# Attention residual: PSUM copy by ScalarE and an accumulating DMA in place of VectorE's add

## Chip, cores and metric

One core of a Trainium2 chip runs the whole program. The metric is device time in microseconds, the median of a few runs. Before the change it is 1727.7 us (three runs: 1727.92, 1726.23, 1727.70).

## What is computed

One adaLN block over x of 8 x 1024 rows with 512 channels: an RWKV-style attention with a residual, then a feed-forward part. The reference, cut to the lines that matter here:

```python
h = _layernorm(x, axis=-1) * (1 + ca) + sa
x = x + ga * _L0_attn_ref(h, ...)          # the residual that the change is about
h = _layernorm(x, axis=-1) * (1 + cb) + sb
x = x + gb * _L0_ffn_ref(h, ...)

# in _L0_attn_ref: xk, xv, xr mix each row with the row before it, per channel
k = jnp.einsum('btc,dc->btd', xk, Wk)
v = jnp.einsum('btc,dc->btd', xv, Wv)
sr = jax.nn.sigmoid(jnp.einsum('btc,dc->btd', xr, Wr))
rwkv = sr * _wkv(w, time_first, k, v)       # a scan over time with a running maximum
return jnp.einsum('btc,dc->btd', rwkv, Wo)
```

All data are float32. The feed-forward part comes after attention, reads the rows that attention stored in the output tensor, and is not touched.

## The kernel before

Attention works through 16 steps of 512 rows (two per batch element), each as four tiles of 128 rows. It is a software pipeline written out by hand: each engine has a function `batch(b, first, last)` with two loops `h` = 0 and 1, and a loop `s` works on three steps at once. Below, a loop with h = 0 is called even, one with h = 1 odd. In loop `s`:

- Step `s+1` is prepared: TensorE transposes its normalised rows into two PSUM banks called `misc` (L508), ScalarE modulates them out of there into `hT` (L327), ScalarE and VectorE form the three mixes (ScalarE L345, VectorE L710), the first two of which are split into a high and a low part (`mix_hi`, ScalarE L355; `mix_lo`, VectorE L717).
- Step `s` goes through the recurrence in two units `u` and `u+1` of 256 channels each: projections k, v and r on TensorE (L526 to L528 in three matmuls on high and low parts for k and v, L531 for r), their copies out of PSUM by ScalarE (L365 for k and v, L374 and L375 for r), VectorE's running maximum (L737) and the key less this maximum (L741), ScalarE's state weights (L385 to L393) and output weights (L402 to L410), VectorE's scans for denominator and numerator (L748, L760), the output products, a logarithm and an exponential on ScalarE (L414, L419), and the output itself (L799).
- Step `s-1` is finished: TensorE multiplies its output with the gated weights `wo_ga` (L549) into the same two `misc` banks, VectorE adds x to it (L814, function `residual`, two tiles in the middle of the loop and two at its end) and SP stores the 512 rows.

The `misc` banks are shared: whoever writes a bank next waits for `res_ready`, which counts tiles whose residual has left PSUM, or for `hT_ready`. The transposes for step `s+1` wait so at the start of loop `s`:

```python
elif old:
    pe.wait_ge(res_ready, s * 4 - 9 + c)
```

where `s` is the step that is transposed. So the first of them waits for the third tile of the loop before, the second for the fourth. The third and fourth tile of `out_project` wait for `res_ready` of the first and second.

Each engine runs its list in order, with no planner: an instruction that waits holds up all behind it on its engine. SP's list has, per loop, the load of the gate row (even loops), the load of x for two steps ahead once the transposes are done, and then the residual's transfers: x of step `s-1` into `xres`, once the last store is done, and the store of `xres`, once all four tiles are added. POOL does nothing in attention but fill an identity matrix and a constant.

After the last loop come two matmul groups for the modulation of the feed-forward part, then the last step's four output tiles one by one. The feed-forward part begins when the last store has landed; its first loads read those rows.

Of the kernel before, what the change touches and what calls it, by code (L numbers as in the profile page):

```python
# [21 lines left out]
ALU = mybir.AluOpType  # L22
ACT = mybir.ActivationFunctionType
# [6 lines left out]
B, T, C = 8, 1024, 512  # L30
CT = C // P
ST = 512
TT_ = ST // P
STEPS = B * T // ST
# [11 lines left out]
def attention(nc, io, per, scratch, out):  # L46
# [6 lines left out]
    with ExitStack() as ctx:  # L53
# [3 lines left out]
        def sem(name):  # L57
            return ctx.enter_context(nc.semaphore(name))

        xin = sb("xin", [P, 2, TT_, C])  # L60
        xres = sb("xres", [P, TT_, C])
# [25 lines left out]
        misc = ctx.enter_context(nc.psum_tensor("misc", [P, 2, ST], F32))  # L87
# [55 lines left out]
        wt_odd = sem("wt_odd")  # L143

        x_loaded = [sem("x_loaded0"), sem("x_loaded1")]
        xres_loaded = sem("xres_loaded")
        gate_loaded = sem("gate_loaded")
        out_stored = sem("out_stored")
        mod_ready = sem("mod_ready")
        bn_ready = sem("bn_ready")  # L150
        mv_ready = sem("mv_ready")
# [43 lines left out]

        x_rows = io["x"].rearrange("(s t p) c -> s p t c", t=TT_, p=P)
        out_rows = out.rearrange("(s t p) c -> s p t c", t=TT_, p=P)
        block = ctx.enter_context(nc.Block())

        def over_batches(eng, batch):  # L200

            batch(0, first=True, last=False)
            with eng.Fori(1, B - 1) as b:
                batch(b, first=False, last=False)
            batch(B - 1, first=False, last=True)

        @block.sync
        def _(sp):
            def load_x(b, h):
                s = b * 2 + h  # L210
                sp.dma_start(xin[:, h], x_rows[bass.ds(s, 1)].rearrange("o p t c -> (o p) t c")
                             ).then_inc(x_loaded[h], 16)

            def load_gate(b):
                sp.dma_start(gate[:], scratch["gates"][0, bass.ds(b, 1), :].to_broadcast([P, C])
                             ).then_inc(gate_loaded, 16)

            def residual(step, wait_stored):

                if wait_stored:  # L220
                    sp.wait_ge(out_stored, step * 16)
                sp.dma_start(xres[:], x_rows[bass.ds(step, 1)].rearrange("o p t c -> (o p) t c")
                             ).then_inc(xres_loaded, 16)
                sp.wait_ge(res_ready, step * 4 + 4)
                sp.dma_start(out_rows[bass.ds(step, 1)].rearrange("o p t c -> (o p) t c"), xres[:]
                             ).then_inc(out_stored, 16)

            sp.dma_start(c_in, io["c"]).then_inc(c_loaded, 16)
            for i, name in enumerate(("mix_k", "mix_v", "mix_r", "decay", "first")):
                sp.dma_start(chan_rows[i * CT:(i + 1) * CT, :], io[name].rearrange("(c p) -> c p", p=P)  # L230
                             ).then_inc(chan_loaded, 16)
            wmod_rows = io["wmod"].rearrange("(k p) n -> p k n", p=P)
            for m, name in enumerate(("Wk", "Wv", "Wr", "Wo")):
                if m == 2:
                    load_x(0, 0)
                    sp.dma_start(wmod1, wmod_rows[:, :, 0:2 * C]).then_inc(wmod1_loaded, 16)
                sp.dma_start(w_raw[m], io[name].rearrange("(t p) c -> p t c", p=P)).then_inc(w_loaded[m], 16)
            load_x(0, 1)
            sp.dma_start(wmod_ga, wmod_rows[:, :, 2 * C:3 * C]).then_inc(wmod_ga_loaded, 16)
            sp.dma_start(wmod_gb[:], wmod_rows[:, :, 5 * C:6 * C]).then_inc(wmod_gb_loaded, 16)  # L240

            sp.wait_ge(xnT_in_psum, 4)
            load_x(1, 0)

            def batch(b, first, left):

                for h in range(2):
                    s = b * 2 + h
                    if first and h == 1:
                        sp.wait_ge(gate_rows_ready, 1)  # L250
                        sp.dma_start(scratch["gates"].rearrange("g b c -> b g c"), gate_rows).then_inc(gates_stored, 16)
                        sp.wait_ge(gates_stored, 16)
                        load_gate(b)
                    if not first and h == 0:

                        sp.wait_ge(wo_ready, b * 4)
                        load_gate(b)
                    if left > h:

                        sp.wait_ge(xnT_in_psum, s * 4 + 8)  # L260
                        load_x(b + 1 + h, 1 - h)
                    if left == 0 and h == 0:

                        sp.wait_ge(xnT_in_psum, STEPS * 4)
                        sp.dma_start(wmod2.rearrange("p k q c -> p k (q c)"), wmod_rows[:, :, 3 * C:5 * C]
                                     ).then_inc(wmod2_loaded, 16)
                    if not (first and h == 0):
                        residual(s - 1, not first)

            batch(0, True, 2)  # L270
            with sp.Fori(1, B - 2) as b:
                batch(b, False, 2)
            batch(B - 2, False, 1)
            batch(B - 1, False, 0)

            step = STEPS - 1
            sp.wait_ge(out_stored, step * 16)
            sp.dma_start(xres[:], x_rows[step]).then_inc(xres_loaded, 16)
            for t in range(TT_):
                sp.wait_ge(res_ready, step * 4 + t + 1)  # L280
                sp.dma_start(out_rows[step, :, t], xres[:, t]).then_inc(out_stored, 16)
            sp.wait_ge(out_stored, (step + TT_) * 16)

        @block.gpsimd
        def _(pool):
            pool.memset(per["ident"][:], 0.0).then_inc(ident_zero, 1)
            pool.memset(per["eps"][:], EPS).then_inc(eps_ready, 1)

            pool.wait_ge(ident_zero, 1)
            pool.affine_select(out=per["ident"][:], in_=per["ident"][:], compare_op=ALU.not_equal, fill=1.0, base=0,  # L290
                               pattern=[[-1, P]], channel_multiplier=1).then_inc(ident_ready, 1)

        @block.scalar
        def _(act):
# [53 lines left out]
            def mix_leading(s, m, old):  # L348

                if old:  # L350

                    act.wait_ge(in_psum[m], s * 2)
                for k in range(0, CT, 2):
                    act.wait_ge(mixsum_ready, s * 12 + 4 * m + k + 2)
                    nc.scalar.activation(mix_hi[:, m, k:k + 2], mix[m][:, k:k + 2], ACT.Copy).then_inc(mixhi_ready, 1)  # L355
# [39 lines left out]
            def output_weights(u, p, old):  # L395
# [13 lines left out]
                act.wait_ge(gb_arg, u * 2 + 2)  # L409
                nc.scalar.activation(gb[:], gb[:], ACT.Exp, scale=-1.0).then_inc(gb_ready, 1)  # L410

            def log_den(u):
                act.wait_ge(full_den_ready, u + 1)
                nc.scalar.activation(ga[:], ga[:], ACT.Ln).then_inc(log_ready, 1)  # L414
# [35 lines left out]
            def batch(b, first, last):  # L450
                for h in range(2):
                    s = b * 2 + h
# [22 lines left out]
                    output_weights(u + 1, 1, True)  # L475
                    if ahead:
                        mix_leading(s + 1, 1, True)
                    if not last:
                        rstd_of(s + 2)
                    evacuate_r(u + 1, True)  # L480
# [7 lines left out]
                    if ahead:  # L488
                        state_weights(u + 2, 0)
                        evacuate_kv(u + 2, 0, 1, True)  # L490
                        output_weights(u + 2, 0, True)
            over_batches(act, batch)
            for q in range(2):
                act.wait_ge(mod2_rows_in_psum, q + 1)
                nc.scalar.activation(mod2_rows[:, q], proj[0][0:B, q], ACT.Copy).then_inc(mod2_rows_ready, 1)

        @block.tensor
        def _(pe):
# [165 lines left out]
        def _(dve):  # L664
# [141 lines left out]
                    nc.vector.tensor_tensor(wo_ga[:, c], per["wT"][:, MO - SPLIT, c], gate[:], ALU.mult  # L806
                                            ).then_inc(wo_ready, 1)

            def residual(step, ts):

                for t in ts:
                    dve.wait_ge(o_in_psum, step * 4 + t + 1)
                    dve.wait_ge(xres_loaded, step * 16 + 16)
                    nc.vector.tensor_tensor(xres[:, t], misc[:, t % 2], xres[:, t], ALU.add).then_inc(res_ready, 1)  # L814

            def transposed_weights(m):
                if m < SPLIT:
                    for c in range(CT):
# [71 lines left out]
            def batch(b, first, last):  # L890
                for h in range(2):
# [39 lines left out]
                    numerator_states(u + 1, 1)  # L931
                    if ahead:
                        add_shifted(s + 1, 1, range(CT))
                    if behind:
                        residual(s - 1, range(0, 2))
                    if ahead:
                        mix_rest(s + 1, 1, (0, 2))
                    if not last:
# [12 lines left out]
                    if ahead:  # L951
                        running_max(u + 2, 0)
                    output(u + 1, 1, 1, h, s, not first)
                    if behind:
                        residual(s - 1, range(2, 4))
                    else:
                        gates()
            over_batches(dve, batch)
            dve.wait_ge(mod2_in_psum, 1)
            modulation_rows(mod2_ps, SCALE2, mod2_ready)  # L960
            residual(STEPS - 1, range(TT_))


def ffn(nc, io, per, out):
# [436 lines left out]
```

## Time and profile before

| What | us |
|---|---|
| median of 3 runs | 1727.7 |
| slowest run | 1727.92 |
| profiled execution, span | 1727.9 |
| TensorE busy | 1606.3 (93%) |
| VectorE busy | 1180.7 (68%) |
| ScalarE busy | 1001.4 (58%) |
| POOL busy | 8.0 |
| end of the last residual add, start of the feed-forward part's loads | 987.1, 989.5 |

The page gives no time of its own for the profiled execution but its span, from the first to the last instruction, and this equals the slowest of the three runs. Busy shares are over the whole span, and attention takes the first 57% of it; so shares have to be read by stretch. A timeline row has the start, the length, the engine, the line, the operation, what is written from what, and in square brackets how long the engine sat idle before it and who ended that. Instructions of one engine overlap a little at their ends, so lengths add up to slightly more than the time they take.

### The profile page before, as it was taken

What the parts mean: (1) busy time and instruction counts of PE and PEld (TensorE: products, weight loads), DVE (VectorE), ACT (ScalarE), POOL (GpSimd) and SP (SyncE); (2) the same over time, 40 slices, a digit from 0 to 9 for tenths busy, and PEclk for the clock granted to TensorE, in tenths of its full rate; (3) what the DMA queues carried; (4) which work ended last, traced back from release to release, by engine and by line L of the source; (5) the groups of instructions that cost most, each with busy time, mean ns of one, the idle gap of its engine ahead of it and who ended that gap; (6) DMA issues with size and microseconds to landing.
All of it is one profiled execution on the core that took longest, in us unless ns stands there. A gap on an engine that the chain in (4) does not pass through costs nothing. (4 is left out here: it accounts for less than half of the span.)

```text
span 1727.9 us, 17469 instructions
## 1 busy us (share of the span) xinstructions
PE 1606.3 (93%) x6085; PEld 1119.3 (65%) x6085; DVE 1180.7 (68%) x1473; ACT 1001.4 (58%) x1379; POOL 8.0 (0%) x11
## 2 busy tenths in 40 slices
PE   5989999989999999999998769999999999999997
PEld 3645565555555555555555258888888888888886
DVE  4899999999999999999999464323232323232335
ACT  4787888888888888888886274222222222222221
POOL 0000000000000000000000010000000000000000
PEclk9999999999999999999999989999999999999999
DMA  7001211122012101221021230101010101010212
GB/s 268 25 7 49 79 73 31 49 73 79 24 49 79 73 30 49 73 79 49 0 104 49 93 127 25 49 0 50 1 49 0 50 1 49 0 49 0 86 49 98
DMA packets 48279, 93.63 MB, mean 54 GB/s; under 512 B 3893, under 2 KB 3913, under 8 KB 48225
## 3 DMA queue, kind: packets, MB, share of 16 engines
q1 hardware_dynamic: 48224, 92.88, 15.3%
q8 instruction: 37, 0.61, 0.1%
q14 instruction: 18, 0.14, 0.0%
HBM read 71.87 MB, written 21.00 MB: 54 GB/s over the span
## 5 line engine op out<-in xcount | busy, mean ns | idle before, releaser
L1095 ACT ACTIVATE h_raw<-up 128x512 f32<-128x512 f32 x128 | 76.5, 598 | 469.8 <-PE up L1187 469.1
L1256 DVE TENSOR_TENSOR h_lo<-h_raw,h_hi 128x512 fp32r<-128x512 f32 x128 | 88.4, 692 | 242.5 <-ACT h_hi L1100 242.5
L526 PE MATMUL proj<-mix_hi,wT_hi 128*128 128x512 f32 x512 | 217.4, 425 | 37.1 <-DVE mix_lo L717 37.1
L549 PE MATMUL misc<-wo_ga,yT 128*128 128x512 f32 x512 | 230.6, 604 | 19.0 <-DVE wo_ga L806 17.9
L1266 DVE TENSOR_TENSOR y<-down,y 128x512 f32<-128x512 f32 x128 | 88.3, 691 | 211.3 <-PE down L1205 211.3
L531 PE MATMUL proj<-whole,wT 128*128 128x512 f32 x512 | 227.8, 598 | 3.9 <-DVE whole L710 3.9
L527 PE MATMUL proj<-mix_lo,wT_hi 128*128 128x512 f32 x512 | 206.8, 404 | 0.0
L528 PE MATMUL proj<-mix_hi,wT_lo 128*128 128x512 f32 x512 | 206.7, 404 | 0.0
L1185 PE MATMUL up<-xT_hi,w_hi 128*128 128x512 f32 x512 | 200.4, 391 | 5.5 <-issue 3.9
L1203 PE MATMUL down<-w_hi,h_hi 128*128 128x512 f32 x512 | 199.3, 389 | 0.9 <-ACT h_raw L1127 0.9
L1187 PE MATMUL up<-xT_hi,w_lo 128*128 128x512 f32 x512 | 199.8, 390 | 0.0
L1186 PE MATMUL up<-xT_lo,w_hi 128*128 128x512 f32 x512 | 199.7, 390 | 0.0
L1205 PE MATMUL down<-w_hi,h_lo 128*128 128x512 f32 x512 | 199.2, 389 | 0.0
L1204 PE MATMUL down<-w_lo,h_hi 128*128 128x512 f32 x512 | 199.2, 389 | 0.0
L549 PEld LDWEIGHTS misc<-wo_ga,yT 128*128 128x128 f32 x512 | 97.6, 193 | 142.3 <-issue 129.4
L531 PEld LDWEIGHTS proj<-whole,wT 128*128 128x128 f32 x512 | 98.1, 192 | 116.0 <-issue 108.8
L526 PEld LDWEIGHTS proj<-mix_hi,wT_hi 128*128 128x128 f32 x512 | 99.2, 194 | 74.8 <-DVE mix_lo L717 27.9
L710 DVE SCALAR_TENSOR_TENSOR whole<-hT,one_less_mix,whole 128x512 f32<-128x512 f32 x192 | 134.9, 746 | 3.9 <-ACT whole L345 3.8
L345 ACT ACTIVATE whole<-hT,chan 128x512 f32<-128x512 f32 x192 | 124.0, 712 | 2.8 <-DVE mix_lo L717 2.8
L527 PEld LDWEIGHTS proj<-mix_lo,wT_hi 128*128 128x128 f32 x512 | 99.2, 194 | 25.1 <-issue 3.6
L528 PEld LDWEIGHTS proj<-mix_hi,wT_lo 128*128 128x128 f32 x512 | 98.8, 193 | 24.3
L1185 PEld LDWEIGHTS up<-xT_hi,w_hi 128*128 128x128 f32 x512 | 96.3, 188 | 27.2 <-issue 4.3
(125 smaller groups left out, 2421.8 us busy)
## 6 DMA issues: line engine op xcount, KB each, us to landing
xin<-in_x SPq DMA_DIRECT2D x16, 1024.0 KB, 5.3
xres<-in_x SPq DMA_DIRECT2D x16, 1024.0 KB, 7.3
ffn_wraw<-in_w SPq DMA_DIRECT2D x16, 1024.0 KB, 5.5
out<-xres SPq DMA_DIRECT2D x15, 1024.0 KB, 4.7
x<-out SPq DMA_DIRECT2D x4, 1024.0 KB, 7.8
out<-y SPq DMA_DIRECT2D x16, 256.0 KB, 2.0
y<-out SPq DMA_DIRECT2D x3, 1024.0 KB, 12.1
whole<-in_wmod SPq DMA_DIRECT2D x1, 2048.0 KB, 14.5
```

The costliest lines, as they stand in the source:

```text
L526: nc.tensor.matmul(proj[m][:, i], hi, mix_hi[:, m, c], start=(c == 0), stop=False)
L527: nc.tensor.matmul(proj[m][:, i], hi, mix_lo[:, m, c], start=False, stop=False)
L528: last = nc.tensor.matmul(proj[m][:, i], lo, mix_hi[:, m, c], start=False, stop=(c == CT - 1))
L531: last = nc.tensor.matmul(proj[m][:, i], per["wT"][:, m - SPLIT, c, d * P:(d + 1) * P], mix[m][:, c], start=(c == 0), stop=(c == CT - 1))
L549: last = nc.tensor.matmul(misc[:, t % 2], yT[:, h, c, t * P:(t + 1) * P], wo_ga[:, c], start=(c == 0), stop=(c == CT - 1))
L710: nc.vector.scalar_tensor_tensor(out=mix[m][:, c], in0=hT[:, c, 0:ST], scalar=per["one_less_mix"][:, m, c:c + 1], in1=mix[m][:, c], op0=AL ...
L1185: nc.tensor.matmul(up[:, f], hi, xT_hi[:, c, ts], start=(c == 0), stop=False)
L1186: nc.tensor.matmul(up[:, f], hi, xT_lo[:, c, ts], start=False, stop=False)
L1187: last = nc.tensor.matmul(up[:, f], lo, xT_hi[:, c, ts], start=False, stop=(c == CT - 1))
L1203: nc.tensor.matmul(down[:, t], hi, w2_hi[:, q, f], start=(f == 0), stop=False)
L1204: nc.tensor.matmul(down[:, t], hi, w2_lo[:, q, f], start=False, stop=False)
L1205: last = nc.tensor.matmul(down[:, t], lo, w2_hi[:, q, f], start=False, stop=(f == FT - 1))
```

## The change

SP copies x of a step straight from the input to the output rows in DRAM. ScalarE copies each output tile from PSUM into `xres`, in two places of its list: tiles 0 and 1 behind the second `mix_hi` and ahead of `rstd_of` and `evacuate_r`, tiles 2 and 3 at the end of the loop behind the output weights of the next unit. POOL then issues DMAs that add two tiles of `xres` to the output rows. `res_ready` now counts ScalarE's copies. VectorE's adds are gone; its other work and TensorE's list stay as they are.

```diff
-            def residual(step, wait_stored):
-                if wait_stored:
-                    sp.wait_ge(out_stored, step * 16)
-                sp.dma_start(xres[:], x_rows[bass.ds(step, 1)].rearrange("o p t c -> (o p) t c")
-                             ).then_inc(xres_loaded, 16)
-                sp.wait_ge(res_ready, step * 4 + 4)
-                sp.dma_start(out_rows[bass.ds(step, 1)].rearrange("o p t c -> (o p) t c"), xres[:]
-                             ).then_inc(out_stored, 16)
+            def residual(step, half, second):
+                if second:
+                    sp.wait_ge(out_stored[1], step * 16)
+                sp.dma_start(out_tokens[bass.ds(step, 1)], x_tokens[bass.ds(step, 1)]).then_inc(x_copied[half], 16)
...
+            def add_to_out(step, pair, half):                     # POOL
+                pool.wait_ge(x_copied[half], pair * 16 + 16)
+                for t in range(0, TT_, 2):
+                    pool.wait_ge(res_ready, step * 4 + t + 2)
+                    pool.dma_start(out_rows[bass.ds(step, 1), :, t:t + 2].rearrange("o p t c -> (o p) t c"),
+                                   xres[:, t:t + 2], accum_op=ALU.add).then_inc(out_stored[t // 2], 16)
...
+            for t in range(TT_):                                  # POOL, last step
+                pool.wait_ge(res_ready, step * 4 + t + 1)
+                pool.dma_start(out_rows[step, :, t], xres[:, t], accum_op=ALU.add).then_inc(out_stored[t // 2], 16)
...
+            def attended(step, ts):                               # ScalarE
+                for t in ts:
+                    act.wait_ge(o_in_psum, step * 4 + t + 1)
+                    if t % 2 == 0:
+                        act.wait_ge(out_stored[t // 2], step * 16)
+                    nc.scalar.activation(xres[:, t], misc[:, t % 2], ACT.Copy).then_inc(res_ready, 1)
...
                         mix_leading(s + 1, 1, True)
+                    if behind:
+                        attended(s - 1, range(0, 2))
                     if not last:
                         rstd_of(s + 2)
                     evacuate_r(u + 1, True)
...
                         output_weights(u + 2, 0, True)
+                    if behind:
+                        attended(s - 1, range(2, 4))
...
-            def residual(step, ts):                               # VectorE
-                for t in ts:
-                    dve.wait_ge(o_in_psum, step * 4 + t + 1)
-                    dve.wait_ge(xres_loaded, step * 16 + 16)
-                    nc.vector.tensor_tensor(xres[:, t], misc[:, t % 2], xres[:, t], ALU.add).then_inc(res_ready, 1)
```

## Rows read from the trace of the kernel before

**Rows 1.** Even, odd loop: length, busy PE, PEld, DVE, ACT, POOL, PEclk, DMA.

```profile
531.40:588.03 56.63, 53.12 (x180) 31.95 (x178) 55.23 (x66) 48.27 (x65) 0.00 (x0) 1.00 0.15 56
588.03:646.16 58.13, 52.55 (x176) 31.48 (x176) 57.59 (x69) 48.39 (x65) 0.00 (x0) 1.00 0.16 59
```

**Rows 2.** Groups of instructions, 300 to 870 us (busy, mean ns | idle before, releaser).

```profile
L748 DVE TENSOR_TENSOR_SCAN state<-state_bufs,state 128x512 f32<-128x512 f32 x38 | 46.7, 1271 | 6.9 <-ACT state_bufs L393 6.9
...
L814 DVE TENSOR_TENSOR xres<-misc,xres 128x512 f32<-128x512 f32 x40 | 25.6, 682 | 0.0
```

**Rows 3.** One line: a plain ScalarE copy of a PSUM bank (ns min/median/max).

```profile
L302 ACT ACTIVATE wT<-proj x4: 577/588/597, 36.5 to 44.5; 128x512 f32<-128x512 f32 x4
```

**Rows 4.** Timeline of VectorE around the second pair and the boundary.

```profile
579.44 1.28 DVE L814 TENSOR_TENSOR xres<-misc,xres 128x512 f32<-128x512 f32 x2
...
582.91 2.46 DVE L748 TENSOR_TENSOR_SCAN state<-state_bufs,state 128x512 f32<-128x512 f32 x2 [0.32 <-ACT state_bufs L393]
...
597.86 2.45 DVE L737 TENSOR_TENSOR_SCAN state<-w,state,k_bufs 128x512 f32<-128x512 f32 x2
```

**Rows 5.** Timeline of ScalarE behind the boundary.

```profile
588.03 1.43 ACT L327 ACTIVATE hT<-misc,mod 128x512 f32<-128x512 f32 x2
...
595.62 1.06 ACT L414 ACTIVATE out_weights<-out_weights 128x1024 f32<-128x1024 f32 x1 [2.02 <-DVE out_weights L783]
596.59 1.01 ACT L365 ACTIVATE k_bufs<-proj 128x1024 f32<-128x1024 f32 x1
```

**Rows 6.** Timeline of TensorE in the even loop and behind the boundary.

```profile
538.97 7.03 PE L531 MATMUL proj<-whole,wT 128*128 128x512 f32 x16
...
555.66 0.49 PE L526 MATMUL proj<-mix_hi,wT_hi 128*128 128x512 f32 x1 [2.80 <-DVE mix_lo L717]
...
580.69 1.04 PE L508 MATMUL misc<-ident,xin 128*128 128x128 f32 x8
...
588.85 1.32 PE L508 MATMUL misc<-ident,xin 128*128 128x128 f32 x8 [1.52 <-ACT hT L327]
```

**Rows 7.** Timeline of VectorE around the first pair, both loops.

```profile
560.45 1.28 DVE L814 TENSOR_TENSOR xres<-misc,xres 128x512 f32<-128x512 f32 x2
...
567.47 0.75 DVE L710 SCALAR_TENSOR_TENSOR whole<-hT,one_less_mix,whole 128x512 f32<-128x512 f32 x1
...
625.60 0.75 DVE L710 SCALAR_TENSOR_TENSOR whole<-hT,one_less_mix,whole 128x512 f32<-128x512 f32 x1
```

**Rows 8.** Timeline of ScalarE around the first pair, both loops.

```profile
552.04 2.54 ACT L345 ACTIVATE whole<-hT,chan 128x512 f32<-128x512 f32 x4
...
559.25 1.06 ACT L355 ACTIVATE mix_hi<-whole 128x1024 fp32r<-128x1024 f32 x1 [0.30 <-DVE whole L710]
560.57 1.06 ACT L355 ACTIVATE mix_hi<-whole 128x1024 fp32r<-128x1024 f32 x1 [0.27 <-DVE whole L710]
...
565.78 2.55 ACT L345 ACTIVATE whole<-hT,chan 128x512 f32<-128x512 f32 x4
...
624.03 2.55 ACT L345 ACTIVATE whole<-hT,chan 128x512 f32<-128x512 f32 x4
```

**Rows 9.** Busy time by stretch of 1 us around two TensorE gaps (columns as rows 1).

```profile
670.00:671.00 1.00, 0.57 (x1) 0.50 (x2) 1.00 (x2) 1.00 (x2) 0.00 (x0) 0.51 0.00 0
...
673.00:674.00 1.00, 1.00 (x5) 0.78 (x5) 1.00 (x3) 0.70 (x1) 0.00 (x0) 0.78 0.00 0
946.00:947.00 1.00, 0.00 (x0) 0.00 (x0) 1.00 (x3) 1.00 (x2) 0.00 (x0) 0.75 0.00 0
```

**Rows 10.** Timeline of VectorE at the end of attention.

```profile
978.47 1.29 DVE L814 TENSOR_TENSOR xres<-misc,xres 128x512 f32<-128x512 f32 x2 [6.49 <-DMA xres<-in_x]
...
986.39 0.69 DVE L814 TENSOR_TENSOR xres<-misc,xres 128x512 f32<-128x512 f32 x1 [2.74 <-PE misc L549]
```

**Rows 11.** DMA issues (count, KB each, median us from issue to landing).

```profile
out<-xres SPq DMA_DIRECT2D x4, 256.0 KB, 2.0
...
y<-out SPq DMA_DIRECT2D x3, 1024.0 KB, 12.1
```

More of the change, by code:

```diff
@@ L145, in attention @@
         x_loaded = [sem("x_loaded0"), sem("x_loaded1")]
-        xres_loaded = sem("xres_loaded")
+        x_copied = [sem("x_copied0"), sem("x_copied1")]
         gate_loaded = sem("gate_loaded")
-        out_stored = sem("out_stored")
+        out_stored = [sem("out_stored0"), sem("out_stored1")]
         mod_ready = sem("mod_ready")
@@ L197, in attention @@
         out_rows = out.rearrange("(s t p) c -> s p t c", t=TT_, p=P)
+        x_tokens = io["x"].rearrange("(s n) c -> s n c", n=ST)
+        out_tokens = out.rearrange("(s n) c -> s n c", n=ST)
         block = ctx.enter_context(nc.Block())
@@ L267, in batch @@
                     if not (first and h == 0):
-                        residual(s - 1, not first)
+                        residual(s - 1, 1 - h, not first)
             batch(0, True, 2)
@@ L274, in _ @@
             batch(B - 1, False, 0)
[L276 to L282, printed above, removed]
+            residual(STEPS - 1, 1, True)
         @block.gpsimd
@@ L291, in _ @@
                                pattern=[[-1, P]], channel_multiplier=1).then_inc(ident_ready, 1)
+            def add_to_out(step, pair, half):
[4 more added lines that the diff above has]
+                                   xres[:, t:t + 2], accum_op=ALU.add).then_inc(out_stored[t // 2], 16)
+            with pool.Fori(0, B - 1) as pair:
+                for half in range(2):
+                    add_to_out(pair * 2 + half, pair, half)
+            add_to_out(STEPS - 2, B - 1, 0)
+            step = STEPS - 1
+            pool.wait_ge(x_copied[1], B * 16)
+            for t in range(TT_):
+                pool.wait_ge(res_ready, step * 4 + t + 1)
+                pool.dma_start(out_rows[step, :, t], xres[:, t], accum_op=ALU.add).then_inc(out_stored[t // 2], 16)
+            for half in range(2):
+                pool.wait_ge(out_stored[half], (step + 2) * 16)
         @block.scalar
@@ L495, in _ @@
                 nc.scalar.activation(mod2_rows[:, q], proj[0][0:B, q], ACT.Copy).then_inc(mod2_rows_ready, 1)
+            attended(STEPS - 1, range(TT_))
         @block.tensor
@@ L933, in batch @@
                         add_shifted(s + 1, 1, range(CT))
-                    if behind:
-                        residual(s - 1, range(0, 2))
                     if ahead:
@@ L953, in batch @@
                     output(u + 1, 1, 1, h, s, not first)
-                    if behind:
-                        residual(s - 1, range(2, 4))
-                    else:
+                    if not behind:
                         gates()
@@ L960, in _ @@
             modulation_rows(mod2_ps, SCALE2, mod2_ready)
-            residual(STEPS - 1, range(TT_))
 def ffn(nc, io, per, out):
```

## The prediction

> **What bounds the kernel now.** I read the page's head first. VectorE is busy for 1180.7 us, 68% of the span, which looks like no bound, but the busy time has to be taken by stage. In two consecutive loops of the attention part, 56.63 and 58.13 us long, VectorE is busy for 55.23 and 57.59 us, TensorE for 53.12 and 52.55, ScalarE for 48.27 and 48.39 [rows 1]. By shares, VectorE is the bound there. The tempting sum follows: the change takes the residual add off VectorE, 0.682 us apiece by the grouped lines and 64 of them [rows 2], some 0.62 us of pitch each, so 4 x 0.62 = 2.5 us a loop.
>
> The same grouping shows the one thing that VectorE does wait for: the scan L748, for ScalarE's state weights L393, 6.9 us in ten loops [rows 2]. A full engine that hands work to and fro with another one is only a bound where its own next instruction is ready. So I went on to the order of time around both places where the adds stand: VectorE [rows 4, 7], ScalarE [rows 5, 8] and TensorE [rows 6]. All of what follows is a walk along these queues.
>
> **Second pair of a loop (tiles 2 and 3): no gain on VectorE.** The pair stands at 579.44 and takes 1.28 us; three statistics follow, and then L748 already waits 0.32 us for ScalarE until 582.91 [rows 4]. ScalarE's chain to there starts at the running maximum's result, which the adds come after. Without the pair, VectorE reaches L748 1.2 us earlier and waits 1.5 us. Gain: 0.
>
> **What the second pair costs elsewhere.** ScalarE's copies stand behind the output weights, that is just ahead of L327 at 588.03 [rows 5]. TensorE's transposes for the next step (L508) write the same PSUM banks and wait for `res_ready`; now they start at 580.69, right behind VectorE's adds [rows 6]. They will start after ScalarE's first copy instead. A copy of 128x512 out of PSUM is 0.588 us here [rows 3]. ScalarE's instructions overlap by some 0.09 us (L414 at 595.62 lasts 1.06, L365 starts at 596.59 [rows 5]), so a pair holds the queue for about 1.0 us (1.2 if they do not overlap). With 588.03 as zero: first copy done at 0.6, second at 1.1; transposes of the first bank 0.65 to 1.25, of the second 1.1 to 1.75. So TensorE moves from -7.34 to +0.65, 8.0 us later, and L327, which needs these transposes, ends near 2.7 instead of 1.43.
>
> Who is queued behind? On ScalarE the reciprocal chain's Ln, L414: it starts at 7.59 (595.62) after waiting for VectorE, 2.02 us of idle, so a delay of 1.3 us of the instructions ahead of it is covered, with 0.6 left. On TensorE the k projection: it runs from 581.48 to 587.33 (the start of the next L508, 588.85, less its idle of 1.52) [rows 6], that is it ends 6.64 us after the transposes begin. Starting them at 0.65 and letting the second bank wait 0.05 more, it ends at 7.35. Its reader L365 starts at 8.56 [rows 5], and VectorE's L737 behind it at 9.83 [rows 4]. So at the full clock the k projection is still 1.1 us early: cost 0.
>
> **The clock takes that cover away.** TensorE's waits in a loop (2.80 us before L526, 1.52 before L508 [rows 6]) are now spread out. Moved 8 us later at one place, TensorE absorbs those waits and collects them in one gap at the loop's boundary: 4.3 us by these two, somewhat more in the odd loop, which has a wait for the gated weights besides. After a gap of 2.8 us the granted clock fell to 0.51 (that is 1.2 GHz) and was back in the slice from 673, 3.4 us later; in a gap of 5.6 us (941.5 to 947.1) it fell before the work resumed [rows 9]. A fall of 3.4 us costs up to 1.7 us of work; after the longer gap part of it passes idle, so 0.4 to 1.7. I take 1.2, in each of the 13 boundaries. The k projection then ends at 8.55 to 8.6, just when L365 would start; on the mean, with some falls longer than others, I put down 0.25 us: 13 x 0.25 = 3.3 us.
>
> **First pair (tiles 0 and 1): the gain is eaten on ScalarE.** Before, VectorE's pair at 560.45 takes 1.28 us; then come two `mix_lo`, `nmr` and more, and L710 for the third mix at 567.47 [rows 7]. Without the pair VectorE is ready for `nmr` at about 562.8. But ScalarE now does the copies between the second `mix_hi` (560.57) and everything after it, so the first L345 of the third mix moves from 565.78 [rows 8] to 566.8 and ends at 567.5. L710, which needs it, starts at 567.55 instead of 567.47. VectorE saves 1.2 us and waits it out: cost 0.08 in an even loop; in the odd loop the same rows (625.60 against 624.03 + 1.0 + 0.71 + 0.06) give 0.2 [rows 7, 8].
>
> In the even loops the late TensorE adds to this. L531, the r projection, starts at 538.97 and ends at 546.0 [rows 6], with much slack to its reader L345 at 552.04 [rows 8]. With the loop's zero at 531.40, the second transposes move from 0.8 to 7.35, 6.55 later, so r ends at 552.55, and with the clock's 1.2 at 553.75: L345 is 1.75 late. The ScalarE queue behind it (four L345, six for the output weights) runs on to the first `mix_hi`, where 0.30 and 0.27 us of waits are absorbed [rows 8]; the second ends 1.1 later, and the third mix with it. Even loops: 7 x (1.07 + 0.08) = 8.05 us. Odd loops, whose r is needed later in the loop: 7 x 0.2 = 1.4 us.
>
> **DMAs.** Before, SP loads x into `xres` and stores the sum. After, SP copies x straight to the output rows, gated only by the second accumulate of the step before it, and POOL issues two accumulating DMAs a step. ScalarE's copy into a half of `xres` waits for that half's accumulate of the step before, issued a loop earlier: some 57 us for a transfer of 512 KB. The slowest 1 MB transfer beside compute landed in 12.1 us [rows 11]; cost 0, and below nothing is excluded since no engine waits for these transfers now inside the loops. SP's x load waits for the transposes as before, about 7 us later, but its reader is a loop away.
>
> **The end of attention.** Here a wait does go: VectorE sits 6.49 us for the reload of x [rows 10]. What is late next is TensorE: its last eight matmul groups wait for the first copy, so the last tile's eviction ends not 6.5 but about 1.4 us earlier than 987.08 [rows 10]. Then the last accumulate must land before the next stage reads the rows. A plain store of 256 KB landed in 2.0 us [rows 11]; an accumulate is not in this trace. Bounds: 2.0, and 12.1 (the slowest row); I take 4.0, near the former since it reads and writes the same 256 KB. Tail: -1.4 + 2.0 = +0.6 us, between -1.4 and +8.7.
>
> The Trainium skill, DMA: Bandwidth & Descriptors, section "Anatomy of one DMA — SWDGE (gpsimd) path", has a fit for DMAs that GpSimd issues, 2.0 us plus the bytes at 436 GB/s, which would be an estimate of 2.6 us for this tile and a tail of -0.8 us. It does not speak of the destination being read as well, so I keep 4.0; nothing here shows either.
>
> **Sum.** 1727.9 + 3.3 + 8.05 + 1.4 + 0.6 = 1741 us. The profiled execution's span, 1727.9 us, is the slowest of the three runs (1727.92), and the median is 1727.7, so the sum is kept as it is.
>
> **Rivals.**
> - VectorE is the bound and the time follows its work (faster). 14 loops x 2.5 us = 35 us less: 1692 us. For it: 57.59 us of 58.13 busy. Against it: L748's wait and L710's, both on ScalarE, which are where each pair's time would come out. It decides from the point where ScalarE reaches both places more than 1 us ahead of VectorE, so that its copies fit in. Short of that, with copies that hold the queue for half as long and no clock loss, it is 0.4 us a loop: 1722. Together 0.10.
> - The clock does not fall, or the fall passes inside the gap: 7 x 0.08 + 7 x 0.2 + 0.6, so 2.6 us: 1730.5, no change that can be measured. For it: several gaps of 2.5 us that left the clock at 1.0. Against: this gap is at least 4.3 us. 0.16.
> - The fall costs far more, since a second one follows at once: 3.4 us lost at each boundary instead of 1.2. L365 is then 2.2 us late 13 times and r 2.2 more 7 times: 1741 + 29 + 15 = 1785. Chance 0.07.
> - The accumulating DMAs are slow enough to hold `xres` or the copies of x: they would have to take over 50 us, four times the slowest row; each step would then wait for the excess, 14 x 3 us if it were 3: 1780. That the copy does what it says is not in doubt otherwise. 0.04.
> - The forecast, 0.63, with its own range 1733 to 1752.
>
> Range: 1729 to 1757, leaving out the faster cases and the long falls (0.21, less what reaches in). A measurement of this kernel tells about 0.2%, 3.5 us, from no change; so faster 0.10, same 0.16, slower 0.74.
>
> **What would show it.** VectorE's busy time falls by 64 x 0.682 = 44 us while the attention part gets no shorter. L748's wait grows from 0.3 to about 1.5 us a loop; L710 waits for ScalarE's L345. TensorE has one wait of 4 us or more for ScalarE's copy ahead of L508, and the granted clock is at half behind it. It is wrong if L508 starts well before L327's old place, if L748 does not wait longer, or if ScalarE waits for a store.

## The result and the profile after

The changed kernel takes 1738.38 us (median of 4 runs, 1737.96 to 1739.3) against 1727.81 us before (4 runs, 1726.23 to 1729.68): a ratio of 1.006, 95% interval 1.0046 to 1.0074. It is slower by 10.6 us; 1741 was forecast, in a range of 1729 to 1757.

Busy time from the page after, engines in one line:

```profile
PE 1609.2 (93%) x6085; PEld 1133.1 (65%) x6085; DVE 1148.3 (66%) x1409; ACT 1036.7 (60%) x1443; POOL 48.1 (3%) x45
```

VectorE has 32.4 us less to do, ScalarE 35.3 us more, and the span grew from 1727.9 to 1736.6 us. The lines moved by 11 to 24: L508 is now L532, L345 L356, L365 L376, L748 L772, L737 L761, L710 L734, L799 L823; the new instructions are ScalarE's copy L429, SP's copy of x L224, and POOL's accumulate L289 (L300 in the last step). The same two loops as in [rows 1], after:

```profile
536.79:593.82 57.03, 52.95 (x177) 32.69 (x176) 52.74 (x61) 50.42 (x69) 2.44 (x2) 0.98 0.23 55
593.82:652.50 58.68, 53.56 (x176) 33.22 (x176) 55.67 (x65) 50.76 (x68) 2.44 (x2) 0.97 0.24 58
```

VectorE's busy time fell by 2.49 and 1.92 us in a loop, and the loops became 0.40 and 0.55 us longer. Where this happens shows in the starts of VectorE's output instruction, two per loop, after less before (us; worked out from both timelines). Each line is the step that was added since the one above it:

```
start before   start after   difference   added
 546.09         550.03          3.94      +0.32   even loop, boundary
 578.30         582.76          4.46      +0.52   even loop, first pair
 605.22         609.98          4.76      +0.30   odd loop, boundary
 636.43         641.34          4.91      +0.15   odd loop, first pair
 660.86         666.11          5.25      +0.34   and so on
```

The pattern repeats from loop to loop, with one larger boundary and one larger first pair at the end (+0.67 and +0.56); the last loop begins 8.7 us late. Timeline of VectorE after, at the places of [rows 4, 7]:

```profile
565.16 2.36 DVE L741 TENSOR_TENSOR mix_lo<-whole,mix_hi 128x1024 fp32r<-128x1024 f32 x2 [0.67 <-ACT mix_hi L366]
...
571.93 0.75 DVE L734 SCALAR_TENSOR_TENSOR whole<-hT,one_less_mix,whole 128x512 f32<-128x512 f32 x1 [0.79 <-ACT whole L356]
...
587.37 2.46 DVE L772 TENSOR_TENSOR_SCAN state<-state_bufs,state 128x512 f32<-128x512 f32 x2 [1.51 <-ACT state_bufs L404]
...
602.61 2.46 DVE L761 TENSOR_TENSOR_SCAN state<-w,state,k_bufs 128x512 f32<-128x512 f32 x2 [0.20 <-ACT k_bufs L376]
...
630.50 0.75 DVE L734 SCALAR_TENSOR_TENSOR whole<-hT,one_less_mix,whole 128x512 f32<-128x512 f32 x1 [0.90 <-ACT whole L356]
```

What VectorE saved it now waits: 1.51 us instead of 0.32 before the scan, 0.79 and 0.90 us instead of nothing before the third mix, and in the even loop 0.67 us before `mix_lo`. And L761 waits for k, 0.20 us. ScalarE's timeline, in the order of [rows 8] and then [rows 5]:

```profile
557.27 2.56 ACT L356 ACTIVATE whole<-hT,chan 128x512 f32<-128x512 f32 x4 [1.18 <-PE proj L555]
...
564.08 2.00 ACT L366 ACTIVATE mix_hi<-whole 128x1024 fp32r<-128x1024 f32 x2
565.98 1.06 ACT L429 ACTIVATE xres<-misc 128x512 f32<-128x512 f32 x2
...
571.18 2.55 ACT L356 ACTIVATE whole<-hT,chan 128x512 f32<-128x512 f32 x4
...
592.48 1.05 ACT L429 ACTIVATE xres<-misc 128x512 f32<-128x512 f32 x2
593.82 0.78 ACT L338 ACTIVATE hT<-misc,mod 128x512 f32<-128x512 f32 x1 [0.28 <-PE misc L532]
...
601.45 1.03 ACT L376 ACTIVATE k_bufs<-proj 128x1024 f32<-128x1024 f32 x1 [0.31 <-PE proj L552]
```

ScalarE waits for TensorE in three places where it did not before. TensorE's transposes, where [rows 6] had them at 580.69 without a wait, and the granted clock behind the second of these waits (stretch, length, busy PE, PEld, DVE, ACT, POOL, PEclk):

```profile
535.64 1.97 PE L532 MATMUL misc<-ident,xin 128*128 128x128 f32 x8 [5.12 <-ACT xres L429]
...
593.11 1.60 PE L532 MATMUL misc<-ident,xin 128*128 128x128 f32 x8 [4.08 <-ACT xres L429]
```

```profile
592.00:593.00 1.00, 0.00 (x0) 0.00 (x0) 1.00 (x2) 1.00 (x3) 0.00 (x0) 1.00 0.00 0
593.00:594.00 1.00, 0.89 (x6) 0.83 (x7) 1.00 (x1) 0.72 (x3) 0.00 (x0) 0.81 0.00 0
594.00:595.00 1.00, 1.00 (x6) 0.90 (x5) 1.00 (x2) 0.85 (x2) 0.70 (x1) 0.50 0.00 0
...
596.00:597.00 1.00, 1.00 (x3) 0.79 (x3) 1.00 (x1) 1.00 (x2) 0.00 (x0) 0.50 1.03 49
597.00:598.00 1.00, 1.00 (x6) 0.76 (x5) 1.00 (x4) 0.97 (x2) 0.00 (x0) 0.98 1.01 184
```

The gaps collected in one wait of 4.1 and 5.1 us, turn by turn: in ten loops (300 to 870 us) TensorE waited 46.0 us here, where before it waited 26.5, 7.9 and 7.6 us in three places. At the boundary shown the clock fell to 0.50, that is 1.2 GHz, as the work resumed, for some 3.4 us; at the one before, it fell to 0.80 in the slice from 535 and to 0.50 in the next three.

### The profile page after: what moved, and what is told of

Same layout as the page of the kernel before. It is cut to its first block and busy times, and to the rows that moved or that the text cites. A ratio compares the mean times of both kernels' runs of the same rounds, so it can differ in the third digit from the quotient of the medians.

```text
span 1736.6 us, 17553 instructions
## 1 busy us (share of the span) xinstructions
PE 1609.2 (93%) x6085; PEld 1133.1 (65%) x6085; DVE 1148.3 (66%) x1409; ACT 1036.7 (60%) x1443; POOL 48.1 (3%) x45
## 5 line engine op out<-in xcount | busy, mean ns | idle before, releaser
L550 PE MATMUL proj<-mix_hi,wT_hi 128*128 128x512 f32 x512 | 223.9, 437 | 2.2 <-DVE mix_lo L741 2.1
L734 DVE SCALAR_TENSOR_TENSOR whole<-hT,one_less_mix,whole 128x512 f32<-128x512 f32 x192 | 134.9, 746 | 15.3 <-ACT whole L356 15.2
L356 ACT ACTIVATE whole<-hT,chan 128x512 f32<-128x512 f32 x192 | 124.2, 713 | 12.9 <-PE proj L555 10.0
```

Of the source, the lines that this page charges most:

```text
L550: nc.tensor.matmul(proj[m][:, i], hi, mix_hi[:, m, c], start=(c == 0), stop=False)
L734: nc.vector.scalar_tensor_tensor(out=mix[m][:, c], in0=hT[:, c, 0:ST], scalar=per["one_less_mix"][:, m, c:c + 1], in1=mix[m][:, c], op0=AL ...
```

## The experiments

Theory A is the one of the prediction: VectorE's time ahead of a wait for ScalarE is worth nothing, and the loss comes from where ScalarE's copies stand (TensorE's gap and clock at the boundary, the queue behind the first pair). B: the new DMAs cost the time. C: 64 more copies on ScalarE cost it wherever they stand. Every ratio is to the kernel before, timed in the same round on the same chip: 1727.81 us for the changed kernel, 1728.69 for late_idle, both_idle, dve_copy and keep_busy, 1728.42 on another chip for the last three.

| Run | median us | ratio to before | 95% interval |
|---|---|---|---|
| changed kernel | 1738.38 | 1.006 | 1.0046 to 1.0074 |
| late_idle | 1730.37 | 1.001 | 1.0001 to 1.0019 |
| both_idle | 1720.53 | 0.9944 | 0.993 to 0.9959 |
| dve_copy | 1731.6 | 1.0015 | 1.0006 to 1.0024 |
| keep_busy | 1730.88 | 1.0007 | 0.9998 to 1.0016 |
| first_only | 1719.73 | 0.9947 | 0.9933 to 0.996 |
| second_only | 1730.1 | 1.0006 | 0.9997 to 1.0015 |
| last_plain | 1716.23 | 0.9928 | 0.9915 to 0.9942 |

**dve_copy: the new DMAs alone.**

```diff
 # from the changed kernel: ScalarE's attended() goes, VectorE has at the old places
+                    if t % 2 == 0:
+                        dve.wait_ge(out_stored[t // 2], step * 16)
+                    nc.vector.tensor_copy(xres[:, t], misc[:, t % 2]).then_inc(res_ready, 1)
```

> The new DMAs alone: VectorE empties the tiles into xres by a plain copy at the places where it added before, ScalarE copies none, SP's copies of x and POOL's accumulating DMAs stay. Theory A: the loops are as before the change, and only the end of attention and what lies around the span cost something: 1727.8 + 2 to 3 = 1730 us. Theory B: 1736 us or more.

1731.6 us. VectorE's outputs start within 0.05 us of one constant distance from those of the kernel before, in all loops but the last; the accumulates and the DRAM copies cost nothing there. At the end of attention the next stage's loads start at 991.80 instead of 989.52, 2.3 us, which the interval of the ratio (1.0 to 4.1 us) includes. B falls for the loops.

**late_idle: only the second pair's place.**

```diff
                     inverse(u + 1)
+                    if behind:
+                        attended(s - 1, range(2, 4))
                     if ahead:
                         state_weights(u + 2, 0)
                         evacuate_kv(u + 2, 0, 1, True)
                         output_weights(u + 2, 0, True)
-                    if behind:
-                        attended(s - 1, range(2, 4))
```

> The changed kernel with ScalarE's copies of tiles 2 and 3 moved ahead of the state weights, where ScalarE waits 2.4 us for VectorE's L765. Theory A (the cost is the place of the copies: TensorE's gap and clock at the boundary): the steps of +0.30 us at 13 boundaries and the 0.4 us of the even loops' first half go, 1738.4 - 3.9 - 3.0 = 1731.5 us, TensorE's transposes follow near their old place. Theory B (the new DMAs cost the time) and theory C (64 more copies on ScalarE cost it wherever they stand): 1738 us, no change.

1730.37 us. Against the changed kernel, each boundary gains 0.28 to 0.37 us and each even loop's first pair 0.48 to 0.50 (the last ones 0.68 and 0.89); the odd loops' 0.15 stay. The same 64 copies cost 8 us less: C falls. TensorE's transposes follow without a wait:

```profile
581.86 1.04 PE L532 MATMUL misc<-ident,xin 128*128 128x128 f32 x8
```

**keep_busy: the copies stay late, the gap is filled, the clock does not fall.**

```diff
+            def keep_busy(u):                         # ahead of a loop's first transposes
+                pe.wait_ge(k_ready, u)
+                for i in range(20):
+                    nc.tensor.matmul(proj[0][:, 0], per["wT_hi"][:, 0, 0, 0:P], mix_hi[:, 0, i % CT],
+                                     start=(i == 0), stop=(i == 19))
...
+                        if not first:
+                            keep_busy(u + 1)
                         transposes(s + 1, 1 - h, range(0, 2), not first)
```

> The changed kernel with 20 matmuls of 512 columns more ahead of each loop's first transposes, into a PSUM bank that is about to be overwritten (some 4.7 us, inside the gap of 4.1 to 5.1 us that grows when the clock stays up). Theory A with the clock: the granted clock stays at 1.0, the steps at the boundaries (13 x 0.30) and the clock's part in the even loops (7 x 0.4) go: 1732 us. If the gap costs by itself, not by the clock: 1738 us. If the matmuls overrun the gap: above 1738 us.

1730.88 us, 7.5 us less for 260 matmuls more (20 ahead of each of 13 boundaries). Against the changed kernel the steps that go are the same as in late_idle, 0.28 to 0.36 per boundary and 0.47 to 0.49 in each even loop's first pair (the last ones 0.65 and 0.88), but for the first boundary, of which more below. The copies stand where the change put them, and the transposes still begin 0.63 us after the copies' start (1.05 us at one boundary). Timeline of TensorE in this run, and the clock at the boundary (columns as above):

```profile
584.26 5.23 PE L562 MATMUL proj<-mix_hi,wT_hi 128*128 128x512 f32 x20
589.62 1.14 PE L532 MATMUL misc<-ident,xin 128*128 128x128 f32 x8
```

```profile
589.00:590.00 1.00, 0.87 (x6) 0.43 (x5) 1.00 (x2) 1.00 (x3) 0.00 (x0) 1.00 0.00 0
590.00:591.00 1.00, 1.00 (x9) 0.90 (x8) 1.00 (x2) 0.73 (x3) 0.18 (x1) 1.00 0.00 0
591.00:592.00 1.00, 1.00 (x6) 0.78 (x6) 1.00 (x2) 1.00 (x3) 1.00 (x1) 1.00 0.00 0
```

The first boundary, at 187 us, is a control inside this run. There 2.19 us of gap were left behind the extra matmuls (1.75 and 0.13 us at the two kinds of boundary later on), the clock fell all the same, and both steps stayed as in the changed kernel: 0.38 us at the boundary and 0.51 at the first pair behind it.

```profile
187.00:188.00 1.00, 0.73 (x4) 0.73 (x5) 1.00 (x2) 0.70 (x2) 0.00 (x0) 0.67 0.00 0
188.00:189.00 1.00, 1.00 (x7) 1.00 (x5) 1.00 (x2) 0.60 (x1) 0.58 (x1) 0.50 0.00 0
```

So it is the clock behind the gap, not the lateness of the copies by itself, that the loops paid for.

**both_idle: the first pair ahead of a wait too.** As late_idle, and:

```diff
+                    if behind:
+                        attended(s - 1, range(0, 2))
                     if ahead:
                         mix_leading(s + 1, 1, True)
-                    if behind:
-                        attended(s - 1, range(0, 2))
```

> As late_idle, and tiles 0 and 1 copied ahead of the second mix_hi pair, where ScalarE waits for VectorE's L734. Theory A: the third mix is then no longer held up by the copies, L734 starts 0.5 (even) and 0.8 us (odd loops) earlier than before the change, 14 loops x 0.65 = 9 us below the kernel before, plus what the end of attention costs (about 2 us): 1721 us. B and C: 1738 us.

1720.53 us. Each first pair now gains 0.76 to 0.83 us against the kernel before (0.5 and 0.8 expected; the last even loop 0.45), each boundary nothing beyond 0.02. Of the pair's 1.2 us the rest is waited out: VectorE's third mix waits 0.20 us in the odd loops, and in the even ones, where it waits nothing, `mix_lo` waits 0.34 us for `mix_hi`. The scan still waits:

```profile
560.74 0.74 DVE L734 SCALAR_TENSOR_TENSOR whole<-hT,one_less_mix,whole 128x512 f32<-128x512 f32 x1
...
576.16 2.46 DVE L772 TENSOR_TENSOR_SCAN state<-state_bufs,state 128x512 f32<-128x512 f32 x2 [1.51 <-ACT state_bufs L404]
...
618.04 0.75 DVE L734 SCALAR_TENSOR_TENSOR whole<-hT,one_less_mix,whole 128x512 f32<-128x512 f32 x1 [0.20 <-ACT whole L356]
```

**first_only and second_only: which pair was worth something.** From dve_copy, ScalarE takes over one pair, at its place in both_idle:

```diff
 # first_only: ScalarE, ahead of mix_leading(s + 1, 1, True); VectorE's residual(s - 1, range(0, 2)) goes
+                    if behind:
+                        attended(s - 1, range(0, 2))
 # second_only: ScalarE, behind inverse(u + 1); VectorE's residual(s - 1, range(2, 4)) goes
+                    if behind:
+                        attended(s - 1, range(2, 4))
```

> ScalarE copies tiles 0 and 1 only, ahead of the second mix_hi pair; VectorE empties tiles 2 and 3 by a plain copy at the place of the old add; DMAs as in the change. Theory A (VectorE's work ahead of a wait for ScalarE is free, the first pair's is not): the whole gain of both_idle is the first pair's, so the same time, 1720.5 us, and VectorE's wait before L748's successor is 0.3 us again. Rival (VectorE's busy time sets the loop): half of the gain, 1725 to 1726 us.

> The other half: VectorE empties tiles 0 and 1 by a plain copy at the old place, ScalarE copies tiles 2 and 3 ahead of the state weights. Theory A: no gain, the same as dve_copy, 1731.6 us, with VectorE's wait grown from 0.3 to 1.5 us. Rival (VectorE's busy time): half of the gain, 1726 us.

1719.73 and 1730.1 us. The first pair alone gives all of both_idle's gain (10.9 us over the loops, 10.8 in both_idle); the second alone leaves the length of every loop within 0.02 us of the kernel before. The waits of VectorE's scan in ten loops (300 to 870 us), first_only and then second_only (us in all, times, longest):

```profile
DVE state L769 <- ACT state_bufs L404: 9.0, 15, 2.1
```

```profile
DVE state L769 <- ACT state_bufs L404: 20.9, 15, 3.3
```

The 9.0 us are no growth: the kernel before has the same 9.0 us in 15 waits over the same loops, which end some 10 us later there, and the 6.9 us of [rows 2] leave out the one of 2.1 us at 870.6. In second_only the wait is 11.9 us longer in ten loops, 1.19 us a loop, which is all that the second pair took (1.19 us before, from its start at 579.44 to the next instruction's at 580.63).

**last_plain: the end of attention.** From both_idle, the last step by VectorE's add and plain stores:

```diff
+            sp.wait_ge(in_psum[2], STEPS * 2)         # the mix buffer is free
+            sp.dma_start(whole[:, 1], x_rows[step]).then_inc(x_last, 16)
+            for t in range(TT_):
+                sp.wait_ge(res_ready, step * 4 + t + 1)
+                sp.dma_start(out_rows[step, :, t], xres[:, t]).then_inc(last_stored, 16)
...
+                nc.vector.tensor_tensor(xres[:, t], misc[:, t % 2], whole[:, 1, t], ALU.add).then_inc(res_ready, 1)
```

POOL's last four accumulates and ScalarE's last four copies go.

> both_idle, with the last step alone as before the change: VectorE adds x, which SP loaded in time into a buffer that is free by then, and SP stores the tiles plainly. The accumulate of the last tile takes 4 us from issue to landing, the plain store 2.0, and POOL's own half microsecond goes: 1720.5 - 2.5 = 1718 us. If the accumulate's landing is not what the next stage waits for: 1720.5 us.

1716.23 us, the fastest here, 0.7% below the kernel before. From VectorE's last output to the next stage's loads it takes 23.95 us instead of 26.62 in both_idle. Timelines of the end, the changed kernel and then last_plain:

```profile
993.13 0.60 ACT L429 ACTIVATE xres<-misc 128x512 f32<-128x512 f32 x1 [2.84 <-PE misc L573]
994.21 0.86 POOL L300 DMA_DIRECT2D out<-xres  x1 [2.76 <-ACT xres L429]
998.98 1.30 SPq L1061 DMA_DIRECT2D y<-out  x3
```

```profile
973.02 0.69 DVE L981 TENSOR_TENSOR xres<-misc,whole 128x512 f32<-128x512 f32 x1 [2.74 <-PE misc L575]
976.16 1.76 SPq L1069 DMA_DIRECT2D y<-out  x4
```

From the end of the last tile's eviction to the first load: 5.25 us with the accumulate, 2.45 with the plain store, as it was before (2.44, from [rows 10] and 989.52). The medians differ by more, 4.3 us. They come from two chips, and VectorE's first output, which stands ahead of all copies, comes 2.0 us earlier in this profile than in that of both_idle (at 82.4 and 84.5 us; 82.1 to 84.9 over the nine profiles); only the 2.7 us at the end are shown to come from this edit.

## Why the prediction was right, step by step

- **Second pair, VectorE's gain of 0**: right. L772 waits 1.51 us as forecast (1.5), and second_only shows the 0 by itself.
- **TensorE's move**: right. Counted from the copies' start at 592.48, the transposes begin at 0.63 (0.65 forecast), k is read at 8.97 (8.55 to 8.6) and L761 starts at 10.13 instead of 9.83: 0.30 us a boundary, where 0.25 was put down.
- **The clock takes the cover**: right, and shown by keep_busy. The gaps are 4.1 us behind an even loop (593.11) and 5.1 us behind an odd one (535.64); 4.3 and somewhat more were forecast. One reading on the way was off: the gap before 947.1 in the kernel before is 4.58 us, not 5.6, since the matmuls ahead of it end at 942.52. It is thus as long as the gaps in question, and nearer to them than was thought.

```profile
935.49 7.03 PE L531 MATMUL proj<-whole,wT 128*128 128x512 f32 x16
947.09 8.52 PE L549 MATMUL misc<-wo_ga,yT 128*128 128x512 f32 x16 [4.58 <-DVE wo_ga L806]
```

- **First pair, eaten on ScalarE**: right. Without the clock's part an even loop pays 0.03 us (0.52 less keep_busy's 0.49; 0.08 forecast) and an odd one 0.15 (0.2).
- **The clock's part in the even loops**: the mechanism was right, the size was not: 1.07 us forecast, 0.49 measured. L356 came at 22.26 after the boundary's zero, as worked out (r at 22.35). But 0.3 us of this lateness is the boundary's own, which all the loop shares and which the sum had already; and L366's waits and the queue absorbed more of the rest: the second `mix_hi` ends 0.84 us late behind that zero (31.07 against 30.23), not 1.1. This term is 7 x 0.6 = 4 us too long.
- **DMAs in the loops**: right, by dve_copy. POOL's accumulates take 1.2 us each to issue, beside a VectorE that is busy for 92 and 95% of the loops above, and no copy waited for one. (The rival of slow DMAs has a slip: 14 x 3 us on top of 1741 make 1783, not 1780. No run came near it.)
- **End of attention**: +0.76 us (9.46 at the next stage's loads less 8.70 at the last loop), +0.6 forecast. Its parts were both larger: the evictions gained 2.05 instead of 1.4, the accumulate cost 2.81 instead of 2.0.
- **VectorE's busy time** fell by 32.4 us, not 44: that step failed. Lengths of instructions that overlap were added up, and the loops show 2.49 and 1.92 us where 4 x 0.682 = 2.73 was counted. With the 0.62 us of pitch that the prediction put down itself, it would have said 64 x 0.62 = 40.
- **The sum**: from the two timelines, the boundaries cost 4.5 us (3.3 forecast), the even loops' first pairs 3.6 (8.05), the odd loops' 1.05 (1.4) and the end of attention 0.8 (0.6). That is 9.9 us where 13.35 were forecast, so the number came out nearer to the forecast than its parts, and in part by luck: two terms were too small where one was far too large, and the medians differ by 10.6 us.
- **What lies around the span**: the prediction took the profiled span, 1727.9, for a run's whole time, because it equals one run's. It does not: where both are listed, a run is 1.7 us longer than its span (1738.27 and 1736.6, and the kernel before beside the experiments, 1728.25 and 1726.5). By this the profiled execution before took some 1729.6 us, which fits the slowest of the four runs, 1729.68, and not the median. Spans compare as 1727.9 and 1736.6, 8.7 us, against 13 forecast by the same sum; the rest of the 10.6 between the medians lies within the runs' own spread (1726.23 to 1729.68 before).

The last step's accumulates of 256 KB landed in 4.1 us (median of four, and the last of them 4.06), near the 4.0 taken. The Trainium skill's fit for DMAs from GpSimd (DMA: Bandwidth & Descriptors, "Anatomy of one DMA — SWDGE (gpsimd) path") gives an estimate of 2.6 us for 256 KB, which would have had them land too early. The DMA issues on the profile's page after (count, KB each, median us to landing):

```profile
out<-xres POOLq DMA_DIRECT2D x30, 512.0 KB, 5.7
...
out<-xres POOLq DMA_DIRECT2D x4, 256.0 KB, 4.1
...
out<-in_x SPq DMA_DIRECT2D x16, 7.1
```

The feed-forward part starts 9.46 us late and the span is only 8.7 us longer. That needs no cause of its own: from its first load to the end, this part, which no edit touched, took 737.6 to 739.1 us in the nine profiles (738.35 before, 737.62 after).

## What to carry to other kernels

Work taken off an engine that is 97 to 99% busy is worth what its next instructions that wait for another engine leave of it: here one pair was worth 0 and the other 0.8 us of 1.2. The engine that takes the work over should do it just ahead of one of its own waits, above all where it frees a PSUM bank that another engine waits for; here, moving the same copies by a few lines turned +0.6% into -0.6%. When a chain on TensorE is pushed into one gap, price the clock behind the gap, and try filling it.

## Not expected of the hardware

Twenty useless matmuls per loop (5.2 us on TensorE's timeline) paid for themselves: the granted clock stayed at 1.00 over the boundary shown, against 0.50 for 3.4 us, the mean over the span rose from 0.971 to 0.985, and the kernel was 7.5 us faster. An accumulating DMA of 256 KB took twice the time to land of a plain store of the same tile (4.1 and 2.0 us). The issue on POOL of the 30 accumulates of 256 rows of 2 KB took 1.21 to 1.35 us beside a busy VectorE.
